# Graph and FFN layers on one core: edge scores in quads, and work moved across block and stage boundaries

### What does this kernel compute?

```python
x = x + L0_gnn(...)   # mean over neighbours of x[src], two products
x = x + L0_ffn(...)   # the top half of the nodes by a router's score, FFN 256-1024-256 with gelu
x = x + L1_gnn(...)   # graph attention, 8 heads of 32, see below
x = x + L1_ffn(...)   # 8 experts, the best one per node, with capacity
x = x + L2_gnn(...)   # sum of edge_val * (x @ W_l)[edge_col], and x @ W_r
x = x + L2_ffn(...)   # 8 experts, the best two per node
x = x + L3_gnn(...)   # two GCN layers, normed by degrees
x = x + L3_ffn(...)   # shared hidden layer, one of 8 output matrices per node
```

```python
h = (x @ W.T).reshape(n, 8, 32); h_src, h_dst = h[src], h[dst]
alpha = einsum(h_src, a_src) + einsum(h_dst, a_dst)
enc = relu(edge_attr @ edge_W.T + edge_b).reshape(-1, 8, 32)
alpha = leaky(alpha + sum(enc * h_dst, axis=-1))        # slope 0.2
attn = segment_softmax(alpha, dst)
out = segment_sum(h_src * attn[..., None], dst) + bias
```

### What was edited?

Nine edits, here with the diff cut to its core.

1. **The graph attention's weights and statistics move into the first FFN** (class `GatWeights`, 130 lines): its loads, the folding (before group 4 of 13 on PE), the averaging (before group 10), the splits and the norm statistics (one tile each behind DVE's adds), and the stores.
2. **Feature tiles** begin with one square root for all tiles, and the first turn waits for nothing else.
3. **Edge scores**: the encoding products of four tiles stand together on PE, and ACT converts two tiles per instruction.
4. **Softmax and weighted sum**: the accumulator begins with the bias, written by ACT; POOL's bias adds and its two large clears go, and one small clear comes.
5. **Masks** are written once for the second and third FFN (`shared_masks`), only the two small per-route ones again.
6. **Routes** with weights: DVE sums the denominator, and the weighted one-hots stand ahead of the lists' inversion.
7. **Hand-over into the third graph layer**: the back loads' adds move behind the stage boundary, into the norm, and the first four weight pieces are loaded ahead of it, into the free turned accumulator.
8. **Hand-over into the fourth graph layer**: the first two chunks are loaded ahead of the boundary; the counts beside the third FFN's puts begin with tile 0.
9. The numbers of `PLACED` and `COUNTED` follow.

```diff
-PLACED = (33, 141, 161, 185, 375, 391, 398)
-COUNTED = (98, 300, 338, 350, 364)
+PLACED = (33, 141, 161, 178, 382, 391, 395)
+COUNTED = (104, 300, 342, 353, 367)
...
@@ layer0_ffn, gpsimd @@
+                ahead_of.gpsimd(pool)
                 place_weights_beside(nc, g, pool, PLACED[0], PLACED[1], hidden, 5, NF * (ROWS // G))
...
@@ layer0_ffn, sync @@
+                sp.wait_ge(passed, NT + 1)
+                sp.wait_ge(front.turned, NT)
+                ahead_of.sync(sp)
+                sp.wait_ge(gated, -(-(CE + 2) // D))
+                ahead_of.load_targets(sp)
...
@@ layer0_ffn, tensor @@
+                    if i == 4:
+                        pe.wait_ge(front.placed, NT)
+                        ahead_of.fold(pe)
+                    if i == 10:
+                        ahead_of.average(pe)
...
@@ layer0_ffn, vector @@
+                    if t:
+                        dve.wait_ge(gated, t)
+                        ahead_of.statistics(dve, t - 1)
+                    if 10 <= t < 15:
+                        ahead_of.split_weights(dve, t - 10)
+                    if 15 <= t < 20:
+                        ahead_of.split_attributes(dve, t - 15)
+                    if t == 21:
+                        ahead_of.centre(dve)
...
@@ gat_features, scalar @@
+                nc.scalar.activation(g.rstd[:, :], g.mv[:, :, 1], ACT.Sqrt, bias=g.eps[:, 0:1]).then_inc(root, 1)
+                for t in range(NT):
                     act.wait_ge(turned, t + 1)
...
@@ edge_scores @@
+        encs = lambda t: g.ps[t // 2 % 4][:, t % 2 * D:(t % 2 + 1) * D]
...
                 if t % Q == 0:
-                    pe.wait_ge(attrs[t // Q % PARTS], 64 * (t // U + 1))
-                if t >= 4:
-                    pe.wait_ge(relued, t - 3)
-                nc.tensor.matmul(g.ps[t % 4][:, 0:D], edge_attr[:, t // Q % PARTS, t % Q * P:(t % Q + 1) * P], w_rows[:, :],
-                                 start=True, stop=True).then_inc(encoded, 1)
+                    k = t // Q
+                    pe.wait_ge(attrs[k % PARTS], 64 * (t // U + 1))
+                    if k >= 2:
+                        pe.wait_ge(relued, 2 * (k - 1))
+                    for j in range(Q):
+                        nc.tensor.matmul(encs(t + j), edge_attr[:, k % PARTS, j * P:(j + 1) * P], w_rows[:, :], start=True, stop=True).then_inc(encoded, 1)
...
+            for j in range(ET // 2):
+                t = 2 * j
+                act.wait_ge(encoded, t + 2)
+                if t >= 2 * Q:
+                    act.wait_ge(mixed, t - 2 * Q + 2)
+                nc.scalar.activation(enc[:, t % (2 * Q):t % (2 * Q) + 2, :], g.ps[j % 4][:, :].rearrange("p (k d) -> p k d", k=2), ACT.Relu).then_inc(relued, 1)
...
@@ edge_softmax, gpsimd and scalar @@
-            nc.gpsimd.memset(g.acct[:, 0, :], 0.0).then_inc(blank, 1)
-            pool.wait_ge(turned, len(groups))
-            nc.gpsimd.memset(g.acct[:, 1, :], 0.0).then_inc(cleared, 1)
+            nc.gpsimd.memset(no_edges, 0.0).then_inc(blank, 1)
...
+            for c in range(2):
+                nc.scalar.activation(g.acct[:, c, :], g.ones[:, 0:1].to_broadcast([P, ROWS]), ACT.Copy, scale=bias[:, c:c + 1]).then_inc(begun, 1)
...
@@ weighted_sum, gpsimd @@
-            for t in range(ST):
-                nc.gpsimd.tensor_tensor(g.x[:, t, :], g.x[:, t, :], bias[:, :], ALU.add).then_inc(biased, 1)
             place_weights_beside(nc, g, pool, PLACED[3], PLACED[4], summed, 1, PAIRS)
...
@@ route, vector @@
-                dve.wait_ge(summed, 3)
+                dve.wait_ge(expd, 1)
+                done(nc.vector.tensor_reduce(z[:, :], by_node(shown[:, :, :]), AX.X, ALU.add))
...
@@ third FFN's gate @@
-                route_masks(nc, r, pool)
+                tile_masks(nc, r, pool)
...
@@ second FFN's experts, sync @@
+                for i in range(SOON_WEIGHTS):
+                    sp.dma_start(soon_weights(g, i), weight_rows(g, 0, i)).then_inc(g.soon_in[i], 16)
                 for s in range(2):
                     sp.wait_ge(stored[s], 16 * NR * (E // 2))
...
@@ second FFN's experts, vector @@
-                for (lo, hi), piece in zip(pieces, back_in):
-                    dve.wait_ge(piece, 16)
-                    nc.vector.tensor_tensor(g.x[:, lo:hi, :], g.x[:, lo:hi, :], g.acc[:, lo:hi, :], ALU.add).then_inc(collected, 1)
...
@@ third FFN's experts, sync, and gpsimd @@
+                for s in range(OUT):
+                    sp.wait_ge(stored[s], 16 * ((T2 - 1 - s) // OUT + 1))
+                for c in range(2):
+                    load_held(g, sp, c)
...
-                    if COUNTED[4] <= COUNTED[4] + t - 4 < ET:
-                        place_counts(nc, g, pool, COUNTED[4] + t - 4, COUNTED[4] + t - 3)
+                    if COUNTED[4] + t < ET:
+                        place_counts(nc, g, pool, COUNTED[4] + t, COUNTED[4] + t + 1)
```

455 lines of the change are left out of this document (250 added, 205 removed).

### What did one profiled run look like?

How to read it: one execution, slowest core, us unless ns; L and a number is a source line. 1 busy time by engine, 2 the same in 40 slices (tenths; PEclk the granted TensorE clock), 3 DMA queues, 4 the chain that set the end, 5 groups by cost and what they waited for, 6 DMA issues and landing times. The chain is left out here.

```text
span 3361.6 us, 49223 instructions
## 1 busy us (share of the span) xinstructions
PE 2945.1 (88%) x15129; PEld 2153.0 (64%) x15155; DVE 1971.1 (59%) x4783; ACT 1169.4 (35%) x2540; POOL 2044.0 (61%) x2085
## 2 busy tenths in 40 slices
PE   4887888898899999849996996999969969898898
PEld 3666666687555555539993664555749945456787
DVE  7666666893788989889994445000354444215433
ACT  4555554232233222359993222000233311103310
POOL 5777776765677777587765774677757722000064
PEclk9999999998899999969997998999979979999989
DMA  6555554102788888776654333644142254435263
GB/s 209 185 182 183 185 180 165 49 1 56 229 260 261 260 259 259 238 302 196 198 167 154 100 117 133 208 153 144 29 156 67 68 194 161 146 113 194 116 196 103
DMA packets 286353, 552.64 MB, mean 164 GB/s; under 512 B 63041, under 2 KB 181766, under 8 KB 285590
## 3 DMA queue, kind: packets, MB, share of 16 engines
q1 hardware_dynamic: 202742, 390.15, 34.7%
q0 software_dynamic: 82832, 158.84, 16.5%
q10 hardware_dynamic: 528, 0.52, 0.1%
HBM read 375.63 MB, written 174.69 MB: 164 GB/s over the span
## 5 line engine op out<-in xcount | busy, mean ns | idle before, releaser
L165 POOL DMA_INDIRECT edge_weights<-shares,share_cell x416 | 433.6, 1042 | 181.8 <-issue 80.6
L560 POOL DMA_INDIRECT layer_gnn_sum_rows<-xn_rows,src_cols x416 | 411.7, 990 | 145.3 <-issue 113.8
L156 POOL DMA_INDIRECT edge_counts<-repeats,count_cell x416 | 406.6, 977 | 143.2 <-issue 117.3
L1298 POOL DMA_INDIRECT xn_nodes<-gat_rows,src_cols x416 | 406.0, 976 | 143.9 <-issue 102.9
L1341 PE MATMUL bank<-layer_gnn_h_nodes,layer_gnn_s_onehot_t 128*128 x1664 | 485.0, 414 | 0.9 <-DVE layer_gnn_s_onehot_t L1367 0.2
L626 PE MATMUL bank<-layer_gnn_sum_onehot,layer_gnn_sum_rows 128*128 128x256 f32 x832 | 275.8, 415 | 85.6 <-DMA layer_gnn_sum_rows<-xn_rows,src_cols 77.4
L1341 PEld LDWEIGHTS bank<-layer_gnn_h_nodes,layer_gnn_s_onehot_t 128*128 128x128 f32 x1664 | 283.7, 190 | 79.9 <-issue 4.3
L1356 ACT ACTIVATE layer_gnn_s_enc<-bank 128x256 f32<-128x256 f32 x416 | 159.7, 384 | 396.0 <-PE bank L1334 393.1
L2984 PE MATMUL bank<-layer_gnn_b_weights,xn_nodes 128*128 128x391 f32 x768 | 254.8, 493 | 26.3 <-DMA layer_gnn_b_weights<-edge_weights 26.3
L1645 PE MATMUL bank<-layer_gnn_w_onehot,layer_gnn_w_part 128*128 128x256 f32 x832 | 251.2, 384 | 13.0 <-DVE layer_gnn_w_part L1686 11.8
L761 DVE TENSOR_TENSOR edge_sums_turned<-edge_sums_turned,bank 128x512 f32 x208 | 143.0, 687 | 162.5 <-PE bank L627 159.8
(11 more groups left out here) (647 smaller groups left out, 5970.3 us busy)
## 6 DMA issues: line engine op xcount, KB each, us to landing
kept_rows<-xn_nodes SPq DMA_DIRECT2D x104, 512.0 KB, 4.1
layer_gnn_w_rows<-kept_rows SPq DMA_DIRECT2D x104, 512.0 KB
edge_weights<-layer_gnn_sum_zeros SPq DMA_DIRECT2D x108, 400.0 KB, 3.7
layer_gnn_b_weights<-edge_weights SPq DMA_DIRECT2D x54, 782.0 KB, 4.3
layer_gnn_gcn_sum_counts<-edge_counts SPq DMA_DIRECT2D x50, 836.0 KB
layer_gnn_s_dst_across<-in_dst_row SPq DMA_DIRECT2D x104, 256.0 KB
edge_counts<-edge_sums_turned SPq DMA_DIRECT2D x25, 836.0 KB, 8.6
layer_ffn_e_w<-in_l1f_w SPq DMA_DIRECT2D x16, 1024.0 KB
```

Source lines behind the costliest of these rows:

```text
L156: nc.gpsimd.indirect_dma_start(g.counts, bass.IndirectOffsetOnAxis(ap=g.cell[:, sent(t):sent(t) + 1].bitcast(U32), axis=0), g.repeats[:, s ...
L165: nc.gpsimd.indirect_dma_start(g.weights, bass.IndirectOffsetOnAxis(ap=g.share_cell[:, sent(t):sent(t) + 1].bitcast(U32), axis=0), g.share ...
L560: nc.gpsimd.indirect_dma_start(rows[:, t % U, :], None, table, bass.IndirectOffsetOnAxis(ap=g.srcc[:, t:t + 1].bitcast(U32), axis=0)).then ...
L1298: nc.gpsimd.indirect_dma_start(rows[:, t % RING, :], None, htable, bass.IndirectOffsetOnAxis(ap=g.srcc[:, t:t + 1].bitcast(U32), axis=0)). ...
```

### How long did it take before?

| | |
|---|---|
| timed runs | median 3358.76 us of 3 (3353.95 to 3363.62) |
| the profiled execution | 3363.37 us, its span 3361.6 us |
| granted clock, mean | 0.942 of full speed |
| PE busy | 2945.1 us (88%) |
| DVE busy | 1971.1 us (59%) |
| ACT busy | 1169.4 us (35%) |
| POOL busy | 2044.0 us (61%) |
| L1298 gathers, first and last start | 855.9 and 1396.6 us |

### Did it help?

The edit saved 1.1% of the run time.

The changed kernel takes 3325.56 us (median of 4 runs, 3322.45 to 3328.41), the kernel before, timed beside it, 3358.03 (4 runs). The ratio is 0.9894, 95% interval 0.9881 to 0.9907: faster by 32.5 us between the medians, and by 31 to 40 by the interval. The forecast was 3304 with a range from 3284 to 3328: the sign holds, the size of 55 doesn't, and the range holds by 2 us only. Where the other 15 (between the profiled executions) to 22 us (between the medians) went is the question.

What follows compares the result with a forecast made beforehand. The prediction read each stage's last engine as its bound; in the edge scores, the longest part touched, PE with POOL close behind. Its terms from +1.7 to -20 summed to -55 us: 3304 on median basis, range 3284 to 3328.

Steps and rivals of the forecast that it cites:

- kept cadence: Rival: edge scores stay at 1.30 us a tile, leaving half the tail and the rest: -38, 3321; chance 0.16.
- failing covers: Rival: preparation makes DVE or SP end the first FFN, SP's loads end the gates; 5 us each, 3319; chance 0.13.
- signs of being wrong: Gathers still at 1.30 with waits for DVE, first FFN over 3 us longer, or edge stage over 32 us shorter.
- SP and POOL theirs; POOL now ends the block ... hidden: First FFN: DVE, SP and POOL get small preparation work; DVE's growth was called hidden behind POOL, which ends the block.
- +1.7: First FFN: the preparation's averaging and folding products on PE, which paces the block, cost +1.7 us, bounds 0 and +3.
- cover of 3.5: First FFN's end: DVE's wait of 4.91 us less the boundary's 1.37; DVE's tail could grow by 3.5 unseen.
- the block ends 8 us sooner: Second FFN's experts to third graph layer: adds leave the end but return in the norm; -2.5 us, bounds -6 and 0.
- about 29 us behind the boundary: Sign: POOL's counts of the third graph layer still start this far behind the boundary, itself moved 8 us ahead.
- Edge scores: The bound passes from PE to POOL, 1.28 us a gather (-9.7), and the tail shrinks (-10.3): -20, bounds -32 and -10.
- free POOL: Rival: edge-score gathers take 1.25 us each and every bound falls on its good side: -70, 3289; chance 0.10.
- The clock rival: Edge scores: PE's idling lowers its granted clock; below 0.84 each tile costs; priced at 3366; chance 0.03.
- five small steps: Features -11.3, softmax and weighted sum -5.7, second FFN's gate and route -5.2, third FFN's gate -7.2, its experts -6.1 us.

Runs made afterwards that it cites:

- Experiment 2: Changed kernel with the 16 target loads moved back from the first FFN's end to the start of the feature tiles: 3326.19 us, 0.9894 of the kernel before.
- experiment 3: Changed kernel with the four early weight pieces issued behind the stored rows' loads, at the end of the second FFN's experts: 3327.06 us, 0.9908 of the kernel before.
- experiment 5: Kernel of experiment 3 with twelve weight placements moved from the second FFN's experts into the weighted sum: 3337.41 us, 0.9926 of the kernel before.
- experiment 9: Changed kernel with experiment 3's and experiment 7's edits, and 15 placements moved from first FFN and second FFN's experts to features, softmax and gate: 3317.04 us, 0.9866.
- experiment 12: Kernel of experiment 9 with the early weight pieces issued behind the seventh of eight experts, ahead of the wait for stored rows: 3308.82 us, 0.9853.
- experiment 11: Kernel before with only the edge scores' quads: four encodings together, one conversion for two tiles: 3341.37 us, 0.994 of the kernel before.
- experiment 4: Changed kernel with the edge scores' encodings and conversions tile by tile again, all else as changed: 3348.83 us, 0.9964 of the kernel before.
- experiment 7: Changed kernel with the 16 target loads issued sooner in the first FFN, ahead of the splits' stores: 3327.23 us, 0.9906 of the kernel before.

### Why was the prediction right in sign and short in size?

The range held by its width. The measured 3325.56 lies outside the narrower range that the forecast had for itself (3292 to 3315), and it lies nearer to the rivals of the kept cadence (3321) and the failing covers (3319) than to the forecast, though neither describes what happened. One of the prediction's own signs of being wrong came: a first FFN longer by more than 3 us.

**First FFN, the step that failed: "SP and POOL theirs; POOL now ends the block ... hidden".** The sum priced PE's products (+1.7) and called what SP and POOL issue hidden. POOL was the block's last engine, so whatever delays it shows in full. The preparation's 16 loads did so, by making its placements land late. Experiment 2 shows it: without them the block takes 206.7 us, +1.5 over before. PE's last product stands 1.5 later than before in the changed kernel (200.1 and 198.6 behind the start), where +1.7 was forecast. So that term was right, and a second one of some 10 us was missing. DVE's end moved by 3.1 (200.2 to 203.4), where 1.2 was forecast; it was hidden, with 0.4 left of the cover of 3.5, and that was luck. The prediction's own rule, to ask which engine had long been done, was applied to the engines that wait, and not to the one waited for. The rival of the failing covers came near: it named this block and its target loads, but DVE or SP as the engine, and 5 us; its two other places, the gates, did not fail.

**Hand-over, the step that failed: "the block ends 8 us sooner".** The prediction priced what leaves the end of the stage and the norm behind it, both right to 0.5 us (16.9 to 8.4, and 45.6 to 45.1). It left out what comes in: four loads of 782 KB among the gathers of the last expert, and the 9 additional indirect DMAs that the new tables hand to POOL. They delay the last put by 7.3. Experiments 3, 5, 9 and 12 part this: taking away the loads' collision alone gives nothing, because POOL stands 1.3 us behind and because SP's issuing moves into the tail; with seven placements fewer on POOL as well, the stage falls to 244.6, and with SP's 2.06 out of the tail to 242.4. Behind its first gather the third graph layer was 4.3 us shorter: two counts of 1.27, and another 1.8, of which most is that POOL's steps there stand 1.274 apart and not 1.280. The stage's line of 2.6 itself is within what one trace can be off: experiment 11, with these two stages as before, has 594.3 us for them, as the changed kernel has. The 7.3, read from the put's place in its own stage (232.6 in experiment 11, 239.0 to 240.4 in the seven traces whose experts' stage is the changed kernel's), is not.

The sign "about 29 us behind the boundary" for the counts didn't fit the prediction's own sum, in which they keep their place while the boundary moves; they started 36.6 behind it.

**Edge scores: right in size and in the reason.** A gather each 1.277 us was forecast at 1.28, and the tail at 8.5, measured 8.0 (DVE's first instruction behind it at 1395.85). The reason given was that POOL becomes the bound, with "nearly none" of its gathers waiting for DVE, and so it is: of its 415 gaps none is longer than 0.31. One reading was wrong and did no harm: the 32.7 us of waits for DVE in the kernel before are mostly the shortest gap as well, 81 times 0.30. So POOL was within 9 us of its own pace already, and could gain no more than this whatever PE gave up; the 1.28, taken from the first layer's gathers, is what the stage's own gathers had shown (a mean length of 0.976 and a gap of 0.305). What the prediction had too low is the need of the others: with half of the gathers gone the stage falls by 0.08 a tile only, to 1.19, where it gave DVE 1.155 and PE 1.07. PE and DVE stand within 7% of the bound, and whether the quad's 4.66 in place of 4.3 is PE's own work or its wait for DVE's one-hots these rows don't tell. The rivals of a kept cadence and of a free POOL (1.25) are both excluded by 1.277.

**The clock rival.** The granted clock did fall with the quads, from 1.00 to 0.94 to 0.97, and only with them (experiment 4). It stayed above the 0.84 that the prediction worked out as the point from which it costs, and the stage came out 1.9 us better than forecast. But that point rests on PE's 1.07 a tile. If the measured 1.165 were all PE's work, the same sum (1.165 of 1.277 is 91%, reached at h = 0.18) would put it at 0.91, an estimate, and the row at 0.94 would lie only 0.03 above it. The Trainium skill's rule ("TensorE: Matmul & The Clock Gate", section "A second HAM failure mode: psum-queue depth-cycling"), that short and frequent idling can make the engine swing between its levels, points the right way; its cost does not show here, as the row at 0.94 belongs to a stage whose pace POOL sets.

**The covers at the barriers.** The five small steps at the features, softmax, the two gates and the third FFN's experts sum to -35.5 forecast and -32.6 measured. Reading the wait of the engine behind a barrier and asking who is next is what made them come out. Of the features' missing 1.5, 1.1 is in the drain: DVE's wait behind that stage stayed at 3.15, where 1.1 less was forecast.

**Left open.** Profiled executions are 39.7 us apart, medians 32.5; stages that no edit touches, the first graph layer above all (546 to 553 us from run to run), scatter by that much, so a step of 1 us is read from one trace and not from a time. Why the same loads, issued some 19 us sooner, still cost about two thirds of the 10 (experiment 7) is open: POOL's waits of 5.3 and 4.5 us are there as well, only sooner. So is what makes POOL's queue drain for 8 us and more behind the weighted sum's placements.

### What carries over to other kernels?

When work is moved beside other work, price it on the engine that ends that stage, and count for it everything that is issued on any queue: a transfer costs an engine time if that engine waits for the landing of its own. Divide an engine's idle time by its count before calling it a wait: here 121 "waits" were the shortest gap. Where the gaps of the last engine stay at the shortest length until its end, the stage is full, and the number of small jobs there is a budget (here 204 placements in the weighted sum), to which the draining of its queue belongs; jobs go where the profile shows that engine done well ahead of that. And an early load has a window on both sides: ahead of it stand the transfers that it delays, behind it the end of the stage, where its issuing itself costs.

### What did the runs show of the hardware that was not expected?

- Sixteen loads of 104 KB that spread rows over partitions were used 28 us behind their first issue (experiment 2). In the changed kernel, beside a store of 936 KB, the DMA share was 0.54 from 780 to 800, and indirect DMAs of POOL's queue, whose landing it waits for, held it for 1.9 to 4.7 us at a time.
- Four loads of 782 KB, behind two of 1024 KB for the last expert, drive the DMA share to 1.02 until 1995. Gathered rows asked for in that time held PE for 4.21 us, and the granted clock behind this short stop was 0.50 for 5 us. Issued 24 us later (experiment 12), the four loads cost POOL one wait of 1.29 us and PE none.
- From the last put's end it takes 1.5 us until SP may load the rows back, 0.8 for issuing each of seven loads, and 1.2 for the boundary: a tail of 8.4 us in which SP's issuing is the largest part.
- The draining of POOL's queue at a block's end differs much: from the last placement's end to the barrier it took 8.8 us behind the weighted sum (experiment 5), and 2.1 behind the first FFN (changed kernel).
